# Two cross-attention layers with mixtures of experts on one Trainium2 core: the second wave's expert choices sorted into tiles through memory

## The chip, the cores and the metric

The kernel runs on one core of one Trainium2 chip. The metric is the device time of one execution in microseconds (us). The core has five engines with a queue of instructions each: TensorE (PE, its weight loads PEld), VectorE (DVE), ScalarE (ACT), GpSimd (POOL) and SyncE (SP). They run side by side and wait for each other by semaphores. Data moves between the chip's memory and the core's own memory by DMAs, which SP issues here.

## What is computed

The input is x: 8 batches of 128 tokens of 128 numbers, and a context of 77 rows for each batch. Four blocks follow each other, each of them gated and added to x:

```python
x = x + tanh(g_xattn[0]) * L0_xattn(layernorm(x), ctx, ...)   # 16 heads, quantised weights
x = x + tanh(g_ffn[0])   * L0_ffn(layernorm(x), router_w, w1, w2)
x = x + tanh(g_xattn[1]) * L1_xattn(layernorm(x), ctx, ctx, ...)
x = x + tanh(g_ffn[1])   * L1_ffn(layernorm(x), ...)          # weights mixed per batch

def L0_ffn(hidden, router_w, w1, w2):      # 1024 tokens, 8 experts, 128 -> 256 -> 128
    probs = softmax(hidden @ router_w)
    topk_w, topk_idx = top_k(probs, 2)     # two experts for each token
    topk_w = topk_w / topk_w.sum(-1)
    cw = zeros(T, 8).at[token, topk_idx].add(topk_w)
    h = silu(einsum('td,edf->etf', hidden, w1))
    y = einsum('etf,efd->etd', h, w2)      # every expert on every token
    return einsum('etd,te->td', y, cw)     # only two weights of each token are not zero
```

All numbers are 32-bit floats. The change concerns the second block, `L0_ffn`.

## The kernel before, in words

The 8 batches go in two **waves** of 4 batches (512 tokens). The first attention runs in 16 **steps**, one for each batch and half of the heads (`attention`, line 390 on PE, 869 on ACT, 1146 on DVE). In step i, PE computes scores for the exponentials of step i (`scores`, tile `ps_s`), scores for the row maxima of a later step (`scores_for_max`, tile `ps_a`, `AHEAD_A` steps ahead), turns finished maxima (`turn_maxima`, `TURN_M` steps ahead) and finished outputs (`oT`), and multiplies the exponentials of step i-1 by the values (`values`, line 374, tile `ps_o`). What else has to be done is hung onto a step by hand in `beside_layer0` and `beside_layer1`.

Behind the first attention the experts run **densely**: 16 rounds, n = 0 to 15, 8 experts for the first wave and then 8 for the second. A round is two products on PE: `hidden(n)` (4 instructions of 512 columns as the trace counts them) and `expert_out(n)` (16 of 128 columns, line 478). ACT applies silu between them (line 896), and DVE adds each result to x with its weight (`add_expert`, line 1268, 4 instructions), with weights that are zero for experts that a token has not chosen. `hidden` runs two rounds ahead. Between the rounds stands what prepares the second wave: its output projection (`turn_post0(1)`, `post0(1)`), its layer norm, its router (`route(1)` on PE and DVE, 13 small DVE instructions with a wait between each two), its weights (`route_weights(1)`), and what prepares the second attention: the first wave's queries (`turn_queries(1, 0)`, `queries(1, 0)`) and four `scores_for_max` with their maxima. The second wave's queries are made inside the second attention, in steps 0 to 2.

The second attention is like the first; in its later steps the output projection, the layer norm and the gate of the last block are done for groups of batches (`ENDS` names the steps). The last block mixes weights for each batch (`mix`) and ends with 8 stores.

Every engine runs its own list in the order in which the code writes it; no scheduler moves anything. PSUM banks go round in four rings: `t` and `o` with two banks each, `a` and `s` with one pair of banks each. SP issues all loads at the start, then 12 small copies that spread the second attention's values over `vm1` (line 683), then waits for the end.

## Time and profile before

| What | Value |
|---|---|
| time, median of 3 runs | 233.83 us (233.74 to 233.97) |
| profiled execution, its own time | 233.75 us |
| span of that execution in the trace | 231.9 us |
| PE busy | 216.2 us (93%) |
| DVE busy | 134.4 us (58%) |
| ACT busy | 108.5 us (47%) |
| POOL busy | 30.8 us (13%) |

The difference of 1.85 us between the execution's time and its span lies outside the trace. The profile has a page with the busy share of each engine, and views of the same trace: a timeline (each row a run of equal instructions with its start, its busy time, its engine and line, and in brackets how long the engine had stood idle before and what ended that), a table of busy times by stretches, a view of one line of the code, and groups of instructions. The busy time of a run of PE instructions ends with the drain of the last one, so that the next row can begin before the sum of start and busy time.

### The profile page before, as it was taken

The numbers are of one execution on the slowest core, as the hardware profiler recorded it, in microseconds if no ns is written. First come the engines' busy times: TensorE is split into PE (matmuls) and PEld (weight loads), VectorE is DVE, ScalarE is ACT, GpSimd is POOL, SyncE is SP. The second block draws the span as 40 slices with busy tenths as digits, with TensorE's granted clock in tenths as the row PEclk, the third lists the DMA queues.
The fourth block names the chain that finished last, engine by engine and source line by source line (L and its number), as shares of the span: only waits on it lengthen the run. The fifth ranks groups of instructions, "written<-read, shape, count | busy, mean of one in ns | idle before, by whom it ended". The sixth has DMA issues, their size and how long they took to land.

```text
span 231.9 us, 4790 instructions
## 1 busy us (share of the span) xinstructions
PE 216.2 (93%) x1818; PEld 161.3 (70%) x1818; DVE 134.4 (58%) x441; ACT 108.5 (47%) x234; POOL 30.8 (13%) x57
## 2 busy tenths in 40 slices
PE   0799999999997999999999998999999998999894
PEld 0674666766676576868685676656667776999894
DVE  4888865666969666573852438724555255455311
ACT  4787395453552553427185243344344645003362
POOL 0702000042203312020140000400010112040000
PEclk9999999999999999999999999999999999999999
DMA  6999400000000341000000000000000000020011
GB/s 187 335 408 427 175 3 0 0 3 0 3 0 4 24 27 7 0 0 3 1 0 3 0 0 0 4 0 3 0 3 1 3 0 0 4 90 3 11 34 48
DMA packets 15165, 10.51 MB, mean 45 GB/s; under 512 B 10799, under 2 KB 13983, under 8 KB 14632
## 3 DMA queue, kind: packets, MB, share of 16 engines
q1 hardware_dynamic: 15143, 10.22, 14.1%
q8 instruction: 15, 0.25, 0.4%
q14 instruction: 7, 0.05, 0.1%
HBM read 9.37 MB, written 0.53 MB: 43 GB/s over the span
## 4 chain that ended last, share of the span: by engine, by line
PE 79%; DVE 12%; ACT 2%; DMA 2%; issue 2%; POOL 1%; SPq 0%; ACTq 0%; DVEq 0%
PE ps_s L272 19%; PE ps_a L272 16%; PE ps_o L478 11%; PE ps_o L374 10%; PE ps_t L272 8%; PE ps_t L265 7%; PE ps_o L272 4%; PE ps_t L649 3%; DMA x<-in_x 2%; DVE st L1043 1%; DVE mx L1122 1%; DVE x L1268 1%; DVE lin L1108 1%; ACT lin L865 1%; PE ps_s L278 1%
## 5 line engine op out<-in xcount | busy, mean ns | idle before, releaser
L877 ACT ACTIVATE p<-ps_s 103x768 f32<-103x768 f32 x32 | 25.9, 811 | 33.4 <-PE ps_s L272 33.4
L1122 DVE TENSOR_REDUCE mx<-ps_a 128x8 f32<-128x616 f32 x31 | 24.7, 798 | 20.2 <-PE ps_a L272 19.9
L478 PEld LDWEIGHTS ps_o<-moe,p 128*128 128x128 f32 x256 | 30.6, 192 | 5.3 <-issue 5.1
L478 PE MATMUL ps_o<-moe,p 128*128 128x128 f32 x256 | 31.3, 276 | 0.3 <-DVE x L1268 0.3
L1268 DVE SCALAR_TENSOR_TENSOR x<-ps_o,cw,x 128x128 f32<-128x128 f32 x64 | 18.0, 344 | 19.0 <-PE ps_o L478 18.9
L374 PE MATMUL ps_o<-p,vm 103*36 103x128 f32 x384 | 27.1, 277 | 0.0
L374 PEld LDWEIGHTS ps_o<-p,vm 103*36 103x36 f32 x384 | 18.9, 112 | 7.1 <-issue 6.7
L1022 ACT ACTIVATE q<-ps_o,mb 128x128 f32<-128x128 f32 x32 | 9.1, 368 | 21.5 <-PE ps_o L272 14.9
L896 ACT ACTIVATE p<-ps_s 128x1024 f32<-128x1024 f32 x8 | 8.2, 1025 | 18.7 <-PE ps_s L272 18.7
L724 POOL TENSOR_SCALAR nin<-mv 128x4 f32<-128x4 f32 (+2 forms) x14 | 3.1, 223 | 103.1 <-DVE mv L1046 96.3
L725 POOL TENSOR_TENSOR rstd<-nin,neghalf 128x4 f32<-128x4 f32 (+3 forms) x17 | 15.5, 913 | 1.4
L272 PE MATMUL ps_s<-linT,moe 128*128 128x512 f32 x32 | 15.3, 599 | 0.0
L272 PE MATMUL ps_a<-linT,moe 128*128 128x512 f32 x32 | 15.1, 595 | 0.0
L896 ACT ACTIVATE p<-ps_a 128x1024 f32<-128x1024 f32 x8 | 8.2, 1025 | 14.1 <-PE ps_a L272 14.1
L272 PE MATMUL ps_s<-q,mw 64*103 64x128 f32 x192 | 14.5, 283 | 0.0
L272 PE MATMUL ps_s<-q,kblk 64*103 64x128 f32 x192 | 14.4, 282 | 0.0
L272 PEld LDWEIGHTS ps_s<-q,kblk 64*103 64x103 f32 x192 | 11.2, 165 | 3.3 <-issue 2.7
L272 PEld LDWEIGHTS ps_s<-q,mw 64*103 64x103 f32 x192 | 11.1, 165 | 2.3 <-issue 1.8
L272 PE MATMUL ps_a<-kblk,q 64*128 64x308 f32 x64 | 11.6, 439 | 0.8 <-DVE mx L1122 0.8
L272 PE MATMUL ps_a<-mw,q 64*128 64x308 f32 x60 | 11.2, 450 | 0.8 <-DVE mx L1122 0.8
L885 ACT ACTIVATE oT<-ps_o 128x256 f32<-128x256 f32 x16 | 6.2, 384 | 10.6 <-PE ps_o L374 10.6
L792 ACT ACTIVATE linT<-ps_t 128x512 f32<-128x512 f32 (+1 forms) x12 | 6.1, 506 | 7.6 <-PE ps_t L265 7.6
(180 smaller groups left out, 355.7 us busy)
## 6 DMA issues: line engine op xcount, KB each, us to landing
tw<-in_tw SPq DMA_DIRECT2D x2, 2048.0 KB, 14.7
moe<-in_moe SPq DMA_DIRECT2D x2, 1024.0 KB, 9.0
x<-in_x SPq DMA_DIRECT2D x1, 512.0 KB, 5.3
base<-in_base SPq DMA_DIRECT2D x2, 256.0 KB, 8.1
attn<-mb_row SPq DMA_DIRECT2D x1, 512.0 KB, 3.7
out<-x SPq DMA_DIRECT2D x8, 64.0 KB, 1.5
w<-in_w SPq DMA_DIRECT2D x1, 384.0 KB, 5.8
mw<-in_ctx SPq DMA_DIRECT2D x1, 308.0 KB
```

The costliest lines, as they stand in the source:

```text
L265: ins = pe.transpose(dst, src, ident[0:n, 0:n])
L272: ins = pe.matmul(out, lhsT, rhs, start=True, stop=True)
L374: ins = pe.matmul(o[64 * r:64 * r + VW, a * TOK:(a + 1) * TOK], vm[layer][:, b, c, a, r, :], p32[0:CH, n % PRING, r, c * TOK:(c + 1) * TOK ...
L478: ins = pe.matmul(p[:, k * D:(k + 1) * D], hT[:, n % 2, c, k * TOK:(k + 1) * TOK], moe2[:, n % E0, c, :], start=(c == 0), stop=(c == CK0 - 1))
L649: ins = pe.matmul(p[:, 0:D], uT[:, b % 2, c, :], mw[:, 1, b, c * D:(c + 1) * D], start=(c == 0), stop=(c == CK1 - 1))
L725: pool.tensor_tensor(rstd[0:p, i, 0:n], nin[0:p, i, 0:n], neghalf[0:p, 0:n], ALU.pow).then_inc(sem("rstd"), 1)
L877: act.activation(p32[0:CH, n % PRING, :, :], bank(key)[0:CH, :, 0:NC * TOK], ACT.Exp).then_inc(bank_free(key), 1)
L885: act.activation(oT[:, b % 2, :], bank(key)[:, 0:HALVES * TOK], ACT.Identity).then_inc(bank_free(key), 1)
L896: act.activation(hT[:, n % 2, :, :], bank(("h", n))[:, :, :], ACT.Silu).then_inc(bank_free(("h", n)), 1)
L1022: ins = act.activation(uT[:, b % 2, c, :], bank(("u", b))[:, c * TOK:(c + 1) * TOK], ACT.Gelu_apprx_tanh, bias=mb1[:, c, b:b + 1])
L1122: dve.tensor_reduce(mx[:, b % 3, a, :].rearrange("t (r c) -> t r c", r=SIDES)[:, :, 32:32 + HG], bank(key)[:, :, 0:KEYS].rearrange("t r (h ...
L1268: ins = dve.scalar_tensor_tensor(out=x[:, b, :], in0=bank(("y", n))[:, k * D:(k + 1) * D], scalar=cw[:, w, k, e:e + 1], in1=x[:, b, :], op ...
```

## The change

The first wave stays dense (8 rounds). Of the second wave only experts 0 and 1 stay dense (`DENSE = 2`, so `EXPERTS` is 10 rounds). The choices of the other six experts are sorted:

- `count_slots` (PE) and `place_slots` (DVE, 15 small instructions) work out for each token and each of its two choices a row number in a list that is sorted by expert, each expert's part rounded up to whole tiles of 128 rows. 13 tiles hold any outcome (512 x 2 / 128 + 6 - 1). Choices of experts 0 and 1 get rows behind the list. `tile_u` names the expert of each tile.
- POOL scatters the second wave's normed tokens (4 batches, each twice) into `slots_in` in the chip's memory: 8 indirect DMAs of 128 rows of 512 bytes.
- SP loads the two weight matrices of each tile's expert (256 KB a tile): it reads the expert's number into a register (TENSOR_LOAD) and issues a DMA whose address depends on it. 9 buffers; the other 4 loads come when tiles 0 to 3 are done. Behind the first 9 it loads the sorted rows (`tile_x`), in three DMAs, which wait for all scatters.
- Each tile is turned (PE, then a DVE copy), goes through `tile_hidden`, silu (ACT) and `tile_out`, and a second DVE copy puts it into `tile_y`, from where SP stores it into `slots_out`. On PE the three stages of successive tiles interleave.
- POOL, when all 13 stores have landed, gathers each token's two rows from `slots_out`: 8 indirect DMAs, 4 for each half of the wave. `add_back` (DVE) adds them to x with their weights, in steps 3 and 6 of the second attention (`Q1_BACK`); the second wave's queries are now made in two halves in steps 4, 5, 8 and 9.

Besides, the second wave's output projection, norm and router move up by two to three rounds, one of the two `values_by_key` products moves from the end of the first attention to its step 8, and the second attention takes the first one's order: maxima turned ahead of the next `scores_for_max`, three steps ahead in place of four. The two weight arrays of the experts are joined into one (`moe`), and loads of `sorter` (constants) and two DMAs that clear `slots_in` and part of `slots_out` join the loads at the start.

The core of the diff (a line of "..." marks what is left out):

```diff
-EXPERTS = WAVES * E0
+DENSE = 2
+EXPERTS = E0 + DENSE
+TILES = 2 * WB * TOK // 128 + E0 - DENSE - 1
+SLOTS = TILES * 128
+ROWS_ALL = SLOTS + 2 * WB * TOK
+T_JS = 128
+T_ASIDE = T_JS + TILES
+T_ALL = T_ASIDE + 2 * WB * DENSE
+TBUF, TGROUPS = 9, [0, 4, 9, TILES]
+TROWS = [0, 5, 10, TILES]
...
-AHEAD_A = [3, 4]
-TURN_M = [1, 2]
+AHEAD_A = 3
+TURN_M = 1
...
+V1_MAKE = 8
...
+Q1_BACK, Q1_TURN, Q1_MAKE = [3, 6], [4, 8], [5, 9]
...
-                    if layer == 0:
-                        turn_maxima_of(layer, i)
+                    turn_maxima_of(layer, i)
                     if layer == 0 and i == Q0_MAKE:
                         queries(0, 1)
-                    if i + AHEAD_A[layer] < STEPS:
-                        scores_for_max(layer, i + AHEAD_A[layer])
-                    if layer:
-                        turn_maxima_of(layer, i)
+                    if layer and i in Q1_MAKE:
+                        queries_half(Q1_MAKE.index(i))
+                    if i + AHEAD_A < STEPS:
+                        scores_for_max(layer, i + AHEAD_A)
...
+            def tile_turn(j):
+                if j in TROWS:
+                    pe.wait_ge(sem(f"tile_rows{TROWS.index(j)}"), 16)
+                turn(("txT", j), "t", lambda p: [(p[:, 0:128], tile_x[:, j, :], 128)])
+            def tile_hidden(j):
+                wait_read(pe, ("txT", j))
+                if j in TGROUPS:
+                    g = TGROUPS.index(j)
+                    pe.wait_ge(sem(f"tile_weights{g}"), 16 * (TGROUPS[g + 1] - j))
+                product(("th", j), "as"[j % 2],
+                        lambda p: [(p[:, c, 0:128], tile_w[j % TBUF][:, c * 128:(c + 1) * 128],
+                                    linT[:, WT + 128 * (j % WB):WT + 128 * (j % WB + 1)]) for c in range(CK0)])
+            def tile_out(j):
+                wait_read(pe, ("th", j))
+                p = open_bank(pe, ("ty", j), "o")
+                for c in range(CK0):
+                    ins = pe.matmul(p[:, 0:D], hT[:, j % 2, c, 0:128],
+                                    tile_w[j % TBUF][:, F0 + c * D:F0 + (c + 1) * D], start=(c == 0),
+                                    stop=(c == CK0 - 1))
+                ins.then_inc(bank_full(("ty", j)), 1)
...
+                if i == V1_MAKE:
+                    values_by_key(0)
                 if i == POST_STEP + 7:
-                    values_by_key(0)
+                    values_by_key(1)
                 if i == POST_STEP + 8:
+                    idle_products(1)
                     turn_experts_half(0)
-                    values_by_key(1)
+                    idle_products(2)
...
-                if n == E0 + 3:
-                    scores_for_max(1, 0)
-                if n == E0 + 5:
-                    scores_for_max(1, 1)
+                if n == 1:
+                    turn_post0(1)
+                if n == 3:
+                    turn_experts(1)
                 if n + AHEAD < EXPERTS:
                     hidden(n + AHEAD)
-                if n == 2:
-                    turn_post0(1)
+                if n == 1:
+                    post0(1)
                 if n == 3:
-                    post0(1)
-                if n == 5:
-                    turn_experts(1)
-                if n == 6:
                     route(1)
-                if n == E0 + 1:
-                    turn_queries(1, 0)
-                if n == E0 + 2:
-                    queries(1, 0)
-                if n >= EXPERTS - 2:
-                    scores_for_max(1, n - EXPERTS + 4)
-                if n == EXPERTS - 2:
+                if n == 4:
+                    count_slots()
+            idle_products(2)
+            turn_queries(1, 0)
+            idle_products(3)
+            queries(1, 0)
+            idle_products(2)
+            for j in range(TILES + 2):
+                if j < TILES:
+                    tile_turn(j)
+                if 1 <= j <= TILES:
+                    tile_hidden(j - 1)
+                if j >= 2:
+                    tile_out(j - 2)
+                if j in (4, 7, 10):
+                    scores_for_max(1, (j - 4) // 3)
+                if j == 9:
                     turn_maxima(1, 0)
             for name in ("gate1", "gate2", "tb"):
                 pe.wait_ge(sem("loaded_" + name), 16)
             def beside_layer1(i):
-                if i == 1:
-                    turn_queries(1, 1)
-                if i == 2:
-                    queries(1, 1)
+                if i in Q1_TURN:
+                    turn_queries_half(Q1_TURN.index(i))
...
+            def tile_weights(j):
+                g = [k for k in range(3) if TGROUPS[k] <= j][-1]
+                e = sp.value_load(tile_u[0:1, j:j + 1], min_val=0, max_val=E0 - 1)
+                sp.dma_start(tile_w[j % TBUF], io["moe"][bass.ds(e, 1), :, :].rearrange("e p f -> p (e f)")).then_inc(
+                    sem(f"tile_weights{g}"), 16)
+            sp.wait_ge(sem("slots_cleared"), 16)
+            sp.wait_ge(sem("aside_cleared"), 16)
+            sp.wait_ge(sem("tile_experts"), 1)
+            for j in range(TBUF):
+                tile_weights(j)
+            sp.wait_ge(sem("scattered"), 16 * 2 * WB)
+            for g in range(3):
+                j, j1 = TROWS[g], TROWS[g + 1]
+                sp.dma_start(tile_x[:, j:j1, :], slots_in[128 * j:128 * j1, :].rearrange("(j p) d -> p j d", p=128)
+                             ).then_inc(sem(f"tile_rows{g}"), 16)
+            for j in range(TILES):
+                if j + TBUF < TILES:
+                    wait_full(sp, ("ty", j))
+                    tile_weights(j + TBUF)
+                wait_read(sp, ("ty", j))
+                sp.dma_start(slots_out[128 * j:128 * (j + 1), :], tile_y[:, j, :]).then_inc(sem("tiles_stored"), 16)
...
+            inverse_root(("rms0", 1))
             routed(0)
-            for n in range(EXPERTS):
-                if n == 0:
-                    inverse_root(("rms0", 1))
-                if n == 3:
-                    inverse_root(("moe", 1))
-                if n == 6:
-                    routed(1)
-                if n == E0 - 1:
-                    inverse_root(("q1", 0))
-                if n == E0 + 4:
-                    add_bias(0)
-            inverse_root(("q1", 1))
+            inverse_root(("moe", 1))
+            routed(1)
+            pool.wait_ge(sem("slot_rows"), 1)
+            pool.wait_ge(sem("slots_cleared"), 16)
+            for pick in range(2):
+                for k in range(WB):
+                    pool.indirect_dma_start(
+                        slots_in, bass.IndirectOffsetOnAxis(slot_u[:, pick * WB + k:pick * WB + k + 1], 0),
+                        lin[:, 1, k, :], None).then_inc(sem("scattered"), 16)
+            inverse_root(("q1", 0))
+            add_bias(0)
+            pool.wait_ge(sem("aside_cleared"), 16)
+            pool.wait_ge(sem("tiles_stored"), 16 * TILES)
+            for half in range(2):
+                for k in range(2 * half, 2 * half + 2):
+                    for pick in range(2):
+                        pool.indirect_dma_start(
+                            mid[:, pick, k, :], None, slots_out,
+                            bass.IndirectOffsetOnAxis(slot_u[:, pick * WB + k:pick * WB + k + 1], 0)).then_inc(
+                                sem(f"gathered{half}"), 16)
+            for half in range(2):
+                inverse_root(("q1h", half))
             add_bias(1)
...
+            def add_back(half):
+                dve.wait_ge(sem(f"gathered{half}"), 16 * 4)
+                for pick in range(2):
+                    for k in range(2 * half, 2 * half + 2):
+                        ins = dve.scalar_tensor_tensor(out=x[:, WB + k, :], in0=mid[:, pick, k, :],
+                                                       scalar=mm[:, 5 + pick, k:k + 1], in1=x[:, WB + k, :],
+                                                       op0=ALU.mult, op1=ALU.add)
+                    link(ins)
+                statistics(("q1h", half), lambda k: x[:, WB + 2 * half + k, :], 2)
+            def queries_norm_half(half):
+                normalise(("q1h", half), lambda k: lin[:, 1, 2 * half + k, :],
+                          lambda k: x[:, WB + 2 * half + k, :], 2).then_inc(sem("lin_q1"), 1)
...
+                if n == 1:
+                    experts_statistics(1)
+                    experts_norm(1)
                 if n == 3:
-                    experts_statistics(1)
+                    route(1)
+                    dve.tensor_tensor(seen[:, 0:WB, :], oh1, oh2, ALU.add).then_inc(sem("seen"), 1)
                 if n == 4:
-                    experts_norm(1)
-                if n == 6:
-                    route(1)
-                if n == 7:
+                    place_slots()
                     route_weights(1)
                 if n == E0 - 1:
                     queries_start(0)
                 if n == E0:
                     queries_norm(0)
-                if n == E0 + 3:
-                    maxima(1, 0)
-                if n == E0 + 5:
-                    maxima(1, 1)
-                if n == EXPERTS - 2:
+            for j in range(TILES + 2):
+                if j < TILES:
+                    tile_turned(j)
+                if j >= 2:
+                    tile_done(j - 2)
+                if j in (4, 7, 10):
+                    maxima(1, (j - 4) // 3)
+                if j == 9:
                     shift_queries(1, 0)
-                if n >= EXPERTS - 2:
-                    maxima(1, n - EXPERTS + 4)
-            queries_start(1)
             def beside_layer1(i):
-                if i == 0:
-                    queries_norm(1)
+                if i in Q1_BACK:
+                    add_back(Q1_BACK.index(i))
+                if i - 1 in Q1_BACK:
+                    queries_norm_half(Q1_BACK.index(i - 1))
```

What stands in PE's queue where the experts end and the second attention begins, before (`ps_o<-moe,p` is `expert_out`, `ps_a<-kblk,q` is `scores_for_max`, `ps_s<-q,kblk` is `scores`):

```order
L478 MATMUL ps_o<-moe,p 128x128 x8
L272 MATMUL ps_a<-kblk,q 128x308 x2
L272 MATMUL ps_s<-linT,moe 128x512 x2
L478 MATMUL ps_o<-moe,p 128x128 x8
L272 MATMUL ps_a<-kblk,q 128x308 x2
L265 MATMUL ps_t<-const,mx 128x128 x2
L478 MATMUL ps_o<-moe,p 128x128 x8
L272 MATMUL ps_a<-kblk,q 128x308 x2
L272 MATMUL ps_s<-q,kblk 103x128 x6
```

And in the changed kernel, from the last dense round on (`ps_t<-const,y` turns a tile, `ps_a<-linT,mw` and `ps_s<-linT,mw` are `tile_hidden`, `ps_o<-mw,p` is `tile_out`):

```order
L529 MATMUL ps_o<-moe,p 128x128 x16
L315 MATMUL ps_s<-ones 128x128 x2
L302 MATMUL ps_t<-const,lin 128x128 x4
L315 MATMUL ps_s<-ones 128x128 x3
L309 MATMUL ps_t<-linT,w 128x512 x2
L315 MATMUL ps_s<-ones 128x128 x2
L302 MATMUL ps_t<-const,y 128x128 x2
L309 MATMUL ps_a<-linT,mw 128x128 x2
L302 MATMUL ps_t<-const,y 128x128
L309 MATMUL ps_s<-linT,mw 128x128 x2
L564 MATMUL ps_o<-mw,p 128x128 x2
```

The first wave's queries, which stood among the dense rounds, now stand alone between the last dense round and the first tile.

POOL's queue behind the second wave's router, before (the pairs L724 and L725 are an inverse root for a layer norm, L737 adds a bias to x):

```order
L730 TENSOR_TENSOR ediff<-euler,gap 128x4 [waits gap]
L724 TENSOR_SCALAR nin<-mv 128x4 [waits variance]
L725 TENSOR_TENSOR rstd<-nin,neghalf 128x4 [waits pool_chain]
L737 TENSOR_TENSOR x<-x,tgbo 128x512 [waits tgbo,lin_q1]
L724 TENSOR_SCALAR nin<-mv 128x4 [waits variance]
L725 TENSOR_TENSOR rstd<-nin,neghalf 128x4 [waits pool_chain]
L737 TENSOR_TENSOR x<-x,tgbo 128x512 [waits tgbo,lin_q1]
```

And in the changed kernel:

```order
L854 TENSOR_TENSOR ediff<-euler,gap 128x4 [waits gap]
L898 DMA slots_in<-lin,slot_u 2688x128 [waits slots_cleared,slot_rows]
L898 DMA slots_in<-lin,slot_u 2688x128 x7
L848 TENSOR_SCALAR nin<-mv 128x4 [waits variance]
L849 TENSOR_TENSOR rstd<-nin,neghalf 128x4 [waits pool_chain]
L861 TENSOR_TENSOR x<-x,tgbo 128x512 [waits tgbo,lin_q1]
L909 DMA mid<-slots_out,slot_u 128x128 [waits tiles_stored,aside_cleared]
L909 DMA mid<-slots_out,slot_u 128x128 x7
L848 TENSOR_SCALAR nin<-mv 128x2 [waits variance]
L849 TENSOR_TENSOR rstd<-nin,neghalf 128x2 [waits pool_chain]
```

The inverse root of the first wave's query norm now stands behind 8 scatters, and that of the second wave's first half behind 8 gathers.

SP's queue in the changed kernel from the last of the nine early weight loads on (before, SP waits there for the last block; `mw` holds the tiles' weights and results, `y` the sorted rows):

```order
L790 DMA mw<-in_moe 128x512
L802 DMA y<-slots_in 128x5x128 [waits scattered]
L802 DMA y<-slots_in 128x5x128
L802 DMA y<-slots_in 128x3x128
L789 TENSOR_LOAD tile_u [waits full_o1]
L789 ISA x2
L790 ISA
L790 DMA mw<-in_moe 128x512
L809 DMA slots_out<-mw 128x128 [waits free_o1]
L789 TENSOR_LOAD tile_u [waits full_o0]
```

The sorted rows stand behind all nine early weight loads, and each of the four late weight loads behind a finished tile and the store of the tile before it.

## Rows read from the trace of the kernel before

**Rows 1.** Busy times by stretches (start:end length, busy us and count by engine, PEclk, DMA):

```profile
77.70:142.60 64.90, 64.60 (x371) 46.18 (x372) 37.02 (x149) 29.53 (x49) 6.94 (x9) 1.00 0.07 5
216.00:231.90 15.90, 12.19 (x105) 11.76 (x104) 3.32 (x9) 6.86 (x24) 0.00 (x0) 0.97 0.12 34
```

**Rows 2.** Timeline of PE: start us, busy us, line, tile, count; experts and attention:

```profile
77.56 1.96 PE L272 MATMUL ps_a<-linT,moe 128*128 128x512 f32 x4
...
112.31 1.95 PE L478 MATMUL ps_o<-moe,p 128*128 128x128 f32 x16
...
115.81 1.95 PE L478 MATMUL ps_o<-moe,p 128*128 128x128 f32 x16
...
142.69 0.82 PE L272 MATMUL ps_s<-q,kblk 64*103 64x128 f32 x12
```

**Rows 3.** Timeline of PE at the end of the first attention:

```profile
71.99 1.10 PE L272 MATMUL ps_t<-w,y1T 128*77 128x128 f32 x8
...
74.44 0.44 PE L265 MATMUL ps_t<-const,lin 128*128 128x128 f32 x2 [1.07 <-DVE lin L1108]
```

**Rows 4.** Timeline of DVE: router, norm, quantisation of the second wave:

```profile
77.81 0.19 DVE L1233 COPY logit<-ps_t 128x32 f32<-128x32 f32 x1 [1.50 <-PE ps_t L272]
...
80.59 1.13 DVE L1193 SCALAR_TENSOR_TENSOR mid<-mid,rstd,rows 128x128 f32<-128x128 f32 x4
...
84.03 1.13 DVE L1268 SCALAR_TENSOR_TENSOR x<-ps_o,cw,x 128x128 f32<-128x128 f32 x4
88.51 0.16 DVE L1057 TENSOR_TENSOR am<-amax,rstd 128x4 f32<-128x4 f32 x1 [3.35 <-POOL rstd L725]
...
91.22 2.28 DVE L1268 SCALAR_TENSOR_TENSOR x<-ps_o,cw,x 128x128 f32<-128x128 f32 x8
```

**Rows 5.** Timeline of DVE: statistics and norm of the first wave's queries:

```profile
114.45 0.86 DVE L1043 BATCH_NORM_STATS2 st<-x 128x6 f32<-128x128 f32 x4
...
117.21 1.12 DVE L1108 TENSOR_SCALAR lin<-x,mv,rstd 128x128 f32<-128x128 f32 x4 [0.32 <-POOL rstd L725]
```

**Rows 6.** Timeline of all engines: single 128-row tiles of the last group:

```profile
193.06 0.33 PE L265 MATMUL ps_t<-const,lin 128*128 128x128 f32 x1 [0.30 <-DVE lin L1108]
...
194.40 0.29 DVE L1293 COPY linT<-ps_t 128x128 f32<-128x128 f32 x1 [0.42 <-PE ps_t L265]
...
194.82 0.46 PE L272 MATMUL ps_o<-linT,gate 128*128 128x128 f32 x2 [0.23 <-DVE linT L1293]
...
195.37 0.37 ACT L913 ACTIVATE mid<-ps_o,gatec 128x128 f32<-128x128 f32 x1 [0.21 <-PE ps_o L272]
```

**Rows 7.** Timeline of SP's DMA issues (busy is the issue alone):

```profile
9.51 0.90 SPq L657 DMA_DIRECT2D tw<-in_tw x2
...
200.81 0.30 SPq L688 DMA_DIRECT2D mb_row<-mb x1
202.05 0.34 SPq L690 DMA_DIRECT2D attn<-mb_row x1
```

**Rows 8.** View of line 683, issue of one copy, ns min/median/max:

```profile
L683 SPq DMA_DIRECT2D vm<-vm x12: 776/858/1802, 73.8 to 85.4; - x12
```

**Rows 9.** View of line 693, the 8 stores of 64 KB:

```profile
DMA to landing us min/median/max: 1.5/1.5/2.8
```

**Rows 10.** Timeline of POOL: the bias addition:

```profile
147.94 1.27 POOL L737 TENSOR_TENSOR x<-x,tgbo 128x512 f32<-128x512 f32 x1 [1.23 <-DVE lin L1108]
```

**Rows 11.** Timeline of PE: two steps of the first attention, then two of the second:

```profile
51.62 0.91 PE L272 MATMUL ps_s<-q,mw 64*103 64x128 f32 x12
...
56.83 0.76 PE L272 MATMUL ps_t<-w0q,y 128*103 128x64 f32 x6
57.52 0.91 PE L272 MATMUL ps_s<-q,mw 64*103 64x128 f32 x12
...
155.43 0.91 PE L272 MATMUL ps_s<-q,kblk 64*103 64x128 f32 x12
...
160.44 0.91 PE L272 MATMUL ps_s<-q,kblk 64*103 64x128 f32 x12
```

198 lines of the change are left out of this document (152 added, 46 removed).

## Prediction

> **What bounds the kernel now.** The first view to read is the table of busy times by stretches. From 77.7 to 142.6 us, the dense experts, PE is busy for 64.60 of 64.90 us, DVE for 37, ACT for 30, POOL for 7 [rows 1]: PE's queue alone sets this stretch. The timeline then gives its unit: the same product starts at 112.31 and, one expert later, at 115.81, so a dense expert costs 3.50 us [rows 2]. It is 32 blocks of 128 columns (16 instructions of 128 and 4 of 512), so a block costs 0.109 us. The experts begin at 77.56 and the second attention's first scores at 142.69 [rows 2]. Behind 142.69 the change removes nothing; whatever comes later there is lost.
>
> **What is removed and what PE does instead.** Six dense experts go: 6 x 3.50 = -21.0 us. Thirteen tiles come, each 5 blocks (one turn, two for `tile_hidden`, two for `tile_out`): 13 x 5 x 0.109 = +7.1 us. `count_slots` is 5 blocks, +0.55. One of four `scores_for_max` moves into the second attention (0.7 us, back later). `values_by_key(0)` moves into step 8 of the first attention, where PE runs without a gap: its row is busy for 1.10 us, about 1.0 without the drain. At its old end nothing is gained, because PE waits 1.07 us there for DVE's `lin` anyway [rows 3]: +1.0. By PE's work alone, then, the gain would be about 12 us. The rest of this part is what stands in its way: tiles are short chains, not a dense stream, and they hang on five passes through other queues.
>
> **When the tiles can start, by PE.** Shift 142.69 by +1.0 - 21.0 + 0.55 - 0.7: 122.5. Three `scores_for_max` and a turn of maxima (2.4 us) now stand among the tiles, so the tiles would start at 120.1. The queries of the first wave now stand alone, and PE must wait for ACT between their turn and their product: I add 0.8, a turn and a copy [rows 6], since seven idle products are no progress. **120.9.**
>
> **By the sorting chain.** `hidden(0)` starts at 77.56 + 1.0 = 78.6. Ahead of the second wave's router now stand four `expert_out` and six `hidden`, five experts' worth (17.5), and 24 blocks (projection, two turns, router: 2.6): logits at 98.7. DVE must have fed it: from 77.81 the router takes 2.78 us, from 80.59 scaling and weights 3.44, from 88.51 quantisation 2.71 [rows 4]. In the new order the quantised rows are ready near 87 and PE asks for them at 87.3; the norm (2.8 us from statistics, [rows 5]) near 95.3, asked for at 95.6. Both just hold, and I price them at nothing; a DVE that is 0.5 us later costs PE 0.5. Router 2.78 and `seen` 0.2: 101.7. PE counts after its round: 102.9. Thirteen router instructions took 2.78, 0.21 each [rows 4], so eleven of `place_slots` give the rows at **105.4** and four more the experts at **106.3**.
>
> *POOL's scatters.* No indirect DMA is in this trace. A plain issue on SP takes 0.30 to 0.45 us [rows 7]; the copies in many small pieces 0.78 to 1.80, median 0.86 [rows 8], one after another about 1.04. An indirect one also handles each row by itself, so I take the latter: 1.04, bounds 0.45 and 1.80. Eight: POOL is free at 113.7, the last lands 1.5 later [rows 9], 115.2. Queued behind them is the inverse root of the first wave's query norm, which DVE and then PE wait for. Its statistics are ready near 114.0 and DVE wants it after its ninth `add_expert`, near 116.2; the root takes about 1.2, so the scatters are hidden up to 1.2 us each. Above that each 0.1 costs 0.8.
>
> *SP's weight loads.* A register load is not in the trace either. Bounds: nothing beyond the issue, and the round trip of 4 KB through memory, 202.05 - 200.81 = 1.24 [rows 7]. A word from the core's own memory is nearest to the trip, somewhat shorter: 0.85, plus an issue of 0.45 [rows 7]: 1.3 a tile, nine 11.7, done at 118.0. The Trainium skill (DMA: Bandwidth & Descriptors, Latency and other measured facts) states a floor of about 600 ns for such a load; no run here shows it yet. By it the nine would end at 115.8 and the sum would be about 1 us lower. Behind the nine stand the sorted rows: five tiles are 320 KB, and 64 KB land in 1.5 to 2.8 [rows 9], so I take 2.8: **120.8**. PE's 120.9 and this meet: the tiles start at 120.9.
>
> **The tile loop.** Links of a tile [rows 6]: turn 0.33, DVE copy 0.29, two blocks 0.46, ACT 0.37, then 0.46 and 0.29 again, with 0.04 to 0.13 between them. A tile takes some 2.5 us, and three are on the way. On PE an iteration issues 0.55. But from `tile_hidden`'s last issue to `tile_out` of that tile lie 0.2 drain, 0.09, 0.37 and 0.1, so PE waits; and DVE makes two copies in order. Both give 0.70; I take 0.72. Fill 1.2, 13 x 0.72 = 9.4, three maxima of 0.85 on DVE, 0.4 for the turn of maxima, tail 0.5: 14.1, to 135.0. The weights of tiles 9 to 12 come late: SP waits for tile 0 (123.2), then makes four loads of 1.3 with three stores between: 129.8, landed at 131.5, while PE asks at 130.1: +1.4. First scores at about **136.3** against 142.69: **-6.4**.
>
> **The way back, paid in the second attention.** (a) The thirteenth `scores_for_max`: +0.7. (b) Turning maxima first: two steps of the first attention take 57.52 - 51.62 - 0.69 (the extra product, 57.52 - 56.83) = 5.21, two of the second 160.44 - 155.43 = 5.01 [rows 11]; 0.2 for each of six pairs, +1.2. (c) The last tile is stored at 136.3 + 0.3 + 1.5 = 138.1; eight gathers of 1.04 keep POOL until 146.4, and the first four have landed by 144.3. DVE reaches `add_back(0)` at the end of step 3, 136.3 + 4 x 2.6 = 146.7 less a little: the rows are there. But `add_back` (2.0), POOL's root (0.9) and the norm (0.6) then follow each other, and PE asks for the result one step (2.2) later: +1.2. DVE waits in that time too, and its maxima with it. (d) `scores_for_max` now directly follows the product that makes its queries, with ACT's copy between: +0.4. (e) In step 7 DVE waits for POOL's bias addition, 1.27 [rows 10], which before was long done; of its delay I take +0.5, bounds 0 and 1.5. Sum: +4.0. POOL's free time of 146.4 has a slack of 1.6 against DVE's statistics, so gathers too are hidden up to 1.2 us each, and above cost 0.8 for each 0.1.
>
> **Sum.** -6.4 + 4.0 = -2.4 on the execution's own 233.75 us (span 231.9 and 1.85 outside it): **231.4 us.** That execution is 0.08 below the median of 233.83, which changes nothing.
>
> **Rivals.** *Slow indirect DMAs (slower).* The scatters and the gathers stand in POOL's queue ahead of the two norms that PE waits for. Above 1.2 us each, both groups cost: 1.6 us for each 0.1. The gain of 2.4 is gone at about 1.35. At 1.6 the time is 231.4 + 6.2 = 237.6, at the highest row, 1.80 [rows 8], 241. For it: an indirect DMA has 128 addresses to work out, on an engine that takes 1.27 to add 128x512 numbers [rows 10]; against it: the median row is 0.86. The Trainium skill (DMA: Bandwidth & Descriptors, Anatomy of one DMA) gives some 2 us fixed for each DMA from GpSimd, most of it the confirmation of the write; if that overlaps, as the same page has it, POOL is held for less, and the forecast stands; if POOL were held for it, the time would be beyond 241. No run here shows which.
>
> *SP is the bound (slower).* With 1.24 for a register load, nine loads end at 121.5 and the rows land at 124.3, +3.4; the late four cost another 1.2: 236.
>
> *A lower clock (slower).* Tiles leave PE waiting for a quarter of the time. The trace's only stretch below full clock, 0.97, is the last one, where PE is busy for 12.19 of 15.90 [rows 1], so this speaks weakly. At 1.2 GHz the issue of an iteration doubles, 0.72 becomes about 1.15: 15 x 0.43 = +6, 238. By the Trainium skill (TensorE: Matmul & The Clock Gate, Part 1) idle PE time lowers the clock; the row agrees as far as it goes.
>
> *Waits that vanish (faster).* If (c), (d) and (e) are covered by what DVE and PE have in hand, and cheaper loads take away the 1.4 before tile 9: 231.4 - 3.5 = 227.9.
>
> **How the numbers follow.** A median of this kernel can be told from no change at about 0.2%, 0.47 us. The forecast (229 to 234) has 0.47, of which 0.10 lies within 0.2% of before; waits that vanish 0.18; slow indirect DMAs 0.22; SP 0.08; the clock 0.05. Faster: 0.37 + 0.18 = 0.55; same 0.10 and a little of the slower ones, 0.11; slower 0.34. The range takes in the vanished waits, 227.0, and indirect DMAs up to about 1.65 us, 238.5; beyond it lie the worst of the slow cases and a better tile loop than I can see.
>
> **What would show it.** Right: the tiles start near 121 with PE, POOL and SP ready within a microsecond of each other; an iteration of 0.7; a wait of PE ahead of `tile_hidden(9)`; first scores of the second attention near 136; PE waiting for `lin` in step 4. Wrong: POOL's DMAs above 1.2 us each or a register load above 1; a granted clock below 1 between 115 and 136; or a wait that I priced at nothing, DVE's feed of PE in rounds 1 to 4.

## The result, and the profile after

The changed kernel takes 239.87 us (median of four runs, 238.83 to 243.09) against 233.9 for the kernel before, a ratio of 1.0237 [1.0190, 1.0284]: 5.5 us slower by that ratio, where 2.4 faster was forecast. The longest execution, with a lower mean clock (0.979), is left out of the ratio. The profiled execution took 239.3, with a span of 237.5 against 231.9. Its landmarks against those of the prediction:

| landmark | predicted | measured | off by |
|---|---|---|---|
| first dense expert | 78.6 | 79.06 | +0.5 |
| rows of the sort ready / experts ready | 105.4 / 106.3 | 106.1 / 107.0 | +0.7 |
| first tile turned | 120.9 | 122.93 | +2.0 |
| first scores of the second attention | 136.3 | 142.38 | +6.1 |
| end of the span, against before | -2.4 | +5.6 | +8.0 |

So 2 of the 8 us arise before the tiles, 4.05 in the tile loop (19.45 from the first turn to the first scores, where 15.4 were forecast), and the rest behind it: 1.9 up to the end of the span, 2.2 up to the last scores. The row of the tiles in the table of busy times by stretches (columns as in [rows 1]), and that of the step that contains the queries of the first half:

```profile
123.00:142.40 19.40, 17.44 (x134) 14.69 (x132) 9.10 (x29) 6.08 (x15) 0.00 (x0) 1.00 0.38 98
157.00:161.00 4.00, 3.95 (x22) 2.57 (x23) 0.42 (x1) 1.83 (x4) 0.00 (x0) 0.62 0.00 0
```

PE is busy for 17.44 of 19.40 us of the tiles: the loop is work of PE, not a chain with gaps. The second row has a granted clock of 0.62. In the timeline of PE (start, busy, line, tile, count; in brackets the wait and who ended it) some rounds of the loop look like this; L302 is a tile's turn, `mw` on `ps_a`/`ps_s` its `tile_hidden`, L564 its `tile_out`, `kblk` a product for maxima:

```profile
127.48 0.79 PE L309 MATMUL ps_a<-kblk,q 64*128 64x308 f32 x4
128.21 0.33 PE L302 MATMUL ps_t<-const,y 128*128 128x128 f32 x1
129.27 0.68 PE L309 MATMUL ps_a<-linT,mw 128*128 128x128 f32 x4 [0.73 <-DVE mx L1270]
129.79 0.61 PE L564 MATMUL ps_o<-mw,p 128*128 128x128 f32 x4
130.23 0.27 PE L302 MATMUL ps_t<-const,y 128*128 128x128 f32 x1
130.34 0.61 PE L309 MATMUL ps_s<-linT,mw 128*128 128x128 f32 x4
130.79 0.61 PE L564 MATMUL ps_o<-mw,p 128*128 128x128 f32 x4
131.24 0.27 PE L302 MATMUL ps_t<-const,y 128*128 128x128 f32 x1
131.34 0.61 PE L309 MATMUL ps_a<-linT,mw 128*128 128x128 f32 x4
```

From 130.34 to 131.34 a round takes 1.00 us, without a wait. `tile_hidden` and `tile_out` are two products each in the code and **x4** each here, so a tile has 1 + 4 + 4 = 9 rows of 128 columns, 0.98 us at the 0.109 of a dense expert's row. And at 129.27 PE waits 0.73 us for DVE's maximum: the product for maxima ahead of it holds the bank that this tile needs. The loop has two such waits.

Behind the loop, the timeline of PE around the end of step 4 of the second attention, and of DVE and PE in steps 8 and 9:

```profile
153.62 0.85 PE L426 MATMUL ps_o<-p,vm 103*36 103x128 f32 x12
156.74 0.69 PE L302 MATMUL ps_t<-const,lin 128*128 128x128 f32 x2 [2.27 <-DVE lin L1256]
157.36 1.61 PE L309 MATMUL ps_s<-q,kblk 64*103 64x128 f32 x12
...
170.89 0.48 DVE L1317 SCALAR_TENSOR_TENSOR x<-ps_t,tg,x 128x256 f32<-128x256 f32 x1 [1.39 <-POOL x L861]
172.21 0.80 DVE L1270 TENSOR_REDUCE mx<-ps_a 128x8 f32<-128x616 f32 x1
...
173.11 0.41 PE L302 MATMUL ps_t<-const,mx 128*128 128x128 f32 x2 [0.74 <-DVE mx L1270]
```

PE waits 2.27 us for the normalised rows; the scores behind the wait take 1.61 instead of 0.91, so the clock is at its lower level (1.2 GHz). Later DVE waits 1.39 for POOL's bias addition, and PE then 0.74 for DVE.

### The profile page after: what moved, and what is told of

Its sections match the earlier page's. It is cut to its first block, busy times and chain, and to the rows that moved or that the text cites. A ratio compares the mean times of both kernels' runs of the same rounds, so it can differ in the third digit from the quotient of the medians.

```text
span 237.5 us, 5047 instructions
## 1 busy us (share of the span) xinstructions
PE 216.0 (91%) x1849; PEld 164.8 (69%) x1849; DVE 140.5 (59%) x470; ACT 108.6 (46%) x244; POOL 47.1 (20%) x76
## 4 chain that ended last, share of the span: by engine, by line
PE 65%; DVE 15%; POOL 8%; issue 5%; DMA 3%; ACT 2%; SPq 0%; ACTq 0%; DVEq 0%; POOLq 0%
PE ps_s L309 15%; PE ps_a L309 14%; PE ps_o L426 8%; PE ps_t L309 7%; PE ps_t L302 7%; PE ps_o L529 4%; PE ps_o L309 4%; POOL slots_in L898 3%; POOL mid L909 3%; PE ps_t L743 3%; DMA x<-in_x 2%; PE ps_o L564 2%; DVE lin L1256 2%; DVE mx L1270 2%; DVE st L1191 2%
## 5 line engine op out<-in xcount | busy, mean ns | idle before, releaser
L529 PEld LDWEIGHTS ps_o<-moe,p 128*128 128x128 f32 x160 | 19.0, 192 | 2.9 <-issue 2.6
L529 PE MATMUL ps_o<-moe,p 128*128 128x128 f32 x160 | 19.5, 276 | 0.0
L848 POOL TENSOR_SCALAR nin<-mv 128x2 f32<-128x2 f32 (+2 forms) x15 | 3.2, 214 | 68.5 <-DVE mv L1194 60.7
L309 PE MATMUL ps_s<-q,kblk 64*103 64x128 f32 x192 | 15.2, 292 | 0.5 <-ACT p L1015 0.5
L1279 DVE TENSOR_TENSOR q<-ps_t,q 128x256 f32<-128x256 f32 x16 | 6.8, 424 | 13.2 <-PE ps_t L302 13.0
L930 ACT ACTIVATE linT<-ps_t 128x256 f32<-128x256 f32 (+1 forms) x13 | 6.3, 483 | 16.0 <-PE ps_t L302 15.9
L1414 DVE SCALAR_TENSOR_TENSOR x<-ps_o,cw,x 128x128 f32<-128x128 f32 x40 | 11.3, 346 | 3.3 <-PE ps_o L529 3.2
L909 POOL DMA_INDIRECT mid<-slots_out,slot_u x8 | 7.7, 967 | 26.6 <-DMA slots_out<-mw 24.5
L302 PE MATMUL ps_t<-const,lin 128*128 128x128 f32 x40 | 7.7, 297 | 4.6 <-DVE lin L1256 4.6
L309 PE MATMUL ps_a<-linT,moe 128*128 128x512 f32 x20 | 9.5, 597 | 0.0
```

The source lines that it names most:

```text
L302: ins = pe.transpose(dst, src, ident[0:n, 0:n])
L309: ins = pe.matmul(out, lhsT, rhs, start=True, stop=True)
L529: ins = pe.matmul(p[:, k * D:(k + 1) * D], hT[:, n % 2, c, k * TOK:(k + 1) * TOK], moe2[:, n % E0, c, :], start=(c == 0), stop=(c == CK0 - 1))
L909: pool.indirect_dma_start(mid[:, pick, k, :], None, slots_out, bass.IndirectOffsetOnAxis(slot_u[:, pick * WB + k:pick * WB + k + 1], 0)).t ...
L1414: ins = dve.scalar_tensor_tensor(out=x[:, b, :], in0=bank(("y", n))[:, k * D:(k + 1) * D], scalar=cw[:, w, k, e:e + 1], in1=x[:, b, :], op ...
```

## The experiments

**Is a round of the loop bound by PE's rows, or by the chain of copies?** Half of each tile's products left out:

```diff
-  ... for c in range(CK0)])              # tile_hidden, and the same in tile_out
+  ... for c in range(1)])
```

> The changed kernel, but each tile multiplies only one of the two halves of its expert's hidden layer (one product in the first step and one in the second are left out, so the rows of the sorted experts are wrong by half). A tile then shows 5 rows of 128 columns on PE, the number that the prediction used, and not 9. Block count theory (the fp32 product of 128 columns is two rows in the trace, PE issues 9 x 0.109 = 0.98 us per tile and is the bound): the iteration falls from 1.00 to about 0.72, which the chain of copies then sets, the stretch from the first tile's turn to the second attention's first scores from 19.45 to about 15.8, and the time by 3.5 us from that of the changed kernel, to about 236. Rival (the chain of turn, copy, product, copy, or the bank that tiles share with the maxima, sets the iteration; PE's issue fits in it): the iteration stays at 0.95 to 1.00, the time within 1 us of the changed kernel's 239.3.

Measured 238.87 us (238.28 to 239.81), ratio 1.022: next to nothing gained, as the rival had it. But the rounds did get short. PE's timeline shows the turn of tile 10 at 133.27, where the changed kernel has it at 135.67, and then this, with the row of the stretch behind it:

```profile
133.27 0.27 PE L302 MATMUL ps_t<-const,y 128*128 128x128 f32 x1
135.51 0.46 PE L309 MATMUL ps_s<-linT,mw 128*128 128x128 f32 x2 [1.97 <-issue]
135.81 0.56 PE L564 MATMUL ps_o<-mw,p 128*128 128x128 f32 x2
136.30 1.40 PE L309 MATMUL ps_a<-kblk,q 64*128 64x308 f32 x4
...
136.00:142.70 6.70, 6.01 (x22) 4.19 (x21) 2.38 (x7) 2.24 (x5) 0.00 (x0) 0.50 0.11 31
```

At 135.51 PE has waited 1.97 us for the weights of tiles 9 to 12 (the profile names no releaser; those four landings are what this product waits for beside the copy): the wait that the prediction put at 1.4. Behind it the clock is at half for 6.7 us. To separate these from the rounds, each of the last four tiles was given a semaphore of its own:

```diff
-TBUF, TGROUPS = 9, [0, 4, 9, TILES]
+TBUF, TGROUPS = 9, [0, 4, 9, 10, 11, 12, TILES]
```

> The kernel with half of each tile's products (the same part left out), in which the last four tiles wait each for its own weights and not for those of all four. Theory (with 5 rows a tile the iteration is about 0.7 us, and what ate the gain in the run before was the wait of 1.97 us for the last weights and the half clock of 6.7 us behind it): no wait ahead of the tenth tile, full clock through the loop, first scores of the second attention near 138.5 instead of 142.4, the time some 4 us below the changed kernel's in executions with full clock at the end of the first attention, 235.3. Rival (the loop's end is set by something else, such as the copies or the stores): first scores stay at or above 141.

234.98 us (ten runs), ratio 1.0034 [1.0012, 1.0056]; from the first turn (123.48) to the first scores (139.25) it is 15.77 us. The prediction's 15.4 contain 1.4 for the late weights, which nobody waits for here, so 14.0 is what this compares with. A round of it without a product for maxima takes 0.8, where 0.72 was forecast:

```profile
129.41 0.39 PE L309 MATMUL ps_s<-linT,mw 128*128 128x128 f32 x2
129.77 0.49 PE L564 MATMUL ps_o<-mw,p 128*128 128x128 f32 x2
130.10 0.27 PE L302 MATMUL ps_t<-const,y 128*128 128x128 f32 x1
130.21 0.39 PE L309 MATMUL ps_a<-linT,mw 128*128 128x128 f32 x2
```

So four rows of nine are worth 3.7 us of the loop (19.45 less 15.77); in the first run this could not be seen in the time, because a wait and the clock took its place.

**The bank that the maxima share with the tiles.**

```diff
-                if j in (4, 7, 10):
+                if j in (5, 7, 11):          # PE and DVE alike
```

> The changed kernel, but the three products for maxima among the tiles are issued at rounds 5, 7 and 11 instead of 4, 7 and 10, so that each is followed by a tile of the other bank and DVE has a round to read the bank. Theory (two waits of PE of 0.73 us stand ahead of a tile's first product because that product needs the bank which DVE's maximum is still reading): both go, waits of about 0.2 for ACT's read ahead of the products may come in their place, the loop falls from 19.45 to about 18.3, the time by 1.1 us. Rival (the waits only take up slack: the late weights of tiles 9 to 12, or the last copies, end the loop anyway): the loop stays at 19.4 and a wait shows elsewhere.

238.3 us (237.29 to 239.63); the loop is 18.50 instead of 19.45. Both waits of 0.73 are gone, waits of 0.18, 0.18 and 0.46 for ACT stand in their place: so the loop is 0.95 shorter, and nothing else takes that back.

**The clock behind PE's wait in step 4.** Nine idle products (products whose result nobody reads) ahead of the turn:

```diff
                 if i in Q1_TURN:
+                    if i == Q1_TURN[0]:
+                        wait_read(pe, ("S1", i))
+                        idle_products(9)
                     turn_queries_half(Q1_TURN.index(i))
```

> The changed kernel with nine idle products on PE in step 4 of the second attention, ahead of the turn of the first half's normalised rows, where PE waits 2.27 us for them; nine take about 2.0 us. Theory (the wait is what brings the granted clock down from 2.4 to 1.2 GHz for the 4 us behind it, where the scores take 1.61 instead of 0.91 and the queries 1.43): the clock stays up, the wait is nearly filled, and 1.5 to 1.8 us of the time go. Rival (the clock falls there for another reason, or the idle products only delay the turn): the rows behind it stay at half clock or the turn comes later, the time is the same or up to 0.5 us longer.

PE's timeline:

```profile
154.40 2.27 PE L315 MATMUL ps_s<-ones 128*128 128x128 f32 x18
156.73 0.44 PE L302 MATMUL ps_t<-const,lin 128*128 128x128 f32 x2
157.10 0.91 PE L309 MATMUL ps_s<-q,kblk 64*103 64x128 f32 x12
```

The turn comes at the same time (156.73 and 156.74), the clock stays up, and the scores of step 6 start at 161.39 instead of 162.73: 1.34 us. But one trace against one is not enough here. The wait, 1.94 to 2.43 us long, stands uncovered in seven profiled executions of this study; behind it the clock fell in four (the changed kernel and three of its variants), and stayed up in three, in the second run above for one:

```profile
153.78 0.44 PE L302 MATMUL ps_t<-const,lin 128*128 128x128 f32 x2 [2.43 <-DVE lin L1256]
154.15 0.91 PE L309 MATMUL ps_s<-q,kblk 64*103 64x128 f32 x12
```

Where idle products fill it, it stayed up in all three profiled executions. So at this place the fall was seen only behind the open wait, and not each time; what decides it is not shown. The four runs here are 237.9, 237.95, 241.28 and 242.23, the first two with a mean clock of 1.00 and the others of 0.984: another 3 us come and go. The next run shows a place where that happens; no trace of these two executions shows theirs.

**What the moved values cost.** The kernel before with `values_by_key(0)` in step 8 and `values_by_key(1)` a step earlier:

```diff
+                if i == 8:
+                    values_by_key(0)
                 if i == POST_STEP + 7:
-                    values_by_key(0)
+                    values_by_key(1)
                 if i == POST_STEP + 8:
+                    idle_products(1)
                     turn_experts_half(0)
-                    values_by_key(1)
+                    idle_products(2)
```

> The kernel before, with the values of the first four sequences of the second layer made in step 8 of the first attention and those of the other four one step earlier, in the places that the change gives them, and the idle products that it puts in their stead; nothing else. Prediction's step (+1.0, since PE has no gap in step 8 and waits for the norm at the old place anyway): 234.8 to 235.0, the granted clock 1.00 throughout. Rival (the products also kept the clock up at the end of the first attention, where the changed kernel shows half clock in some executions): about 234.8 in some executions and some 3 us more in others, with rows at half clock from the router on.

One execution took 234.92, the other three 238.28 to 238.58 with a mean granted clock of 0.983. PE's timeline of one of those, and the line of the page with the granted clock:

```profile
77.72 1.57 PE L273 MATMUL ps_t<-router,linT 128*128 128x8 f32 x8 [0.45 <-ACT linT L796]
79.14 3.76 PE L273 MATMUL ps_a<-linT,moe 128*128 128x512 f32 x4
82.69 2.96 PE L273 MATMUL ps_s<-linT,moe 128*128 128x512 f32 x4
...
PEclk9999999999999689999999999999999999999998
```

`hidden(0)` takes 3.76 instead of 1.96 [rows 2]. Ahead of it PE waits 0.84 and 0.25 for the norm and 0.45 for ACT's copy, with only short idle products between, where the kernel before has a product of 1.04 us. So the move costs 1 us in every execution and, in three of four, some 3.4 more: the prediction saw the first and not the second. The waits do not bring the fall each time: of the eight profiled executions that have all three of them, `hidden(0)` runs at half clock in three (3.76 us here, in the bias run and in the gathers run below) and at full clock in five, the changed kernel's own among them (1.96). In the four traces with the waits filled or the product back it is at full clock.

The reverse, the changed kernel with both groups of values at their old places:

> The changed kernel with the values of the second layer (both groups of four sequences) made where the kernel before makes them, at the end of the first attention, and without the idle products that the change put there. Theory (their move cost 0.9 us in step 8, and took from the end of the first attention the products that kept the clock up there): hidden(0) starts 0.9 earlier than in the changed kernel, near 78.2, no execution shows half clock at the router, 238.3 in nearly every execution (the half clock of step 6 of the second attention is still in it). Rival (the executions of over 240 us have another cause): some executions are still 3 us longer than the others, with half clock at the router.

`hidden(0)` starts at 77.99 instead of 79.06, of which 0.17 was there already at the third product for maxima (21.29 and 21.46): 0.9 for the move. In the profiled execution the clock is full throughout; the other three (238.42 to 240.31) have mean clocks of 0.993 and 0.985, and no trace shows where, so the rival's long executions aren't excluded for this kernel. In the three kernels at the end, which also fill or remove the wait of step 4, no execution is under 0.998.

**The bias wait.**

```diff
-                        if m == 0:
-                            dve.wait_ge(sem("bias_added"), WAVES)
+                        if m in (0, 2):
+                            dve.wait_ge(sem("bias_added"), 1 + m // 2)
```

> The changed kernel, but DVE waits for the bias addition of the second four sequences where their residual is first added (third group), not at the first group, which needs the first four alone. Theory (the prediction's step (e) was priced at 0.5 and costs 2.8: DVE waits 1.39 us for POOL's addition in step 8, its maxima and the shift behind it come late, PE waits 0.74 and 0.32 and the interval between the scores of steps 9 and 10 is 5.7 us instead of 2.9): DVE's wait goes, that interval falls to about 3.9 (the second half's queries are still made in it), the time by 1.5 to 2.8 us. Rival (the interval is long because the queries of the second half are made in it and follow each other through ACT): the time falls by less than 0.5.

The time, 241.95 (239.06 to 243.14), tells nothing, since the profiled execution has `hidden(0)` at half clock (3.76 us). The trace does: DVE's wait and PE's two are gone, and the scores of steps 9 and 10 start at 175.15 and 179.81, 4.66 apart instead of 5.68. That is 1.0, below the 1.5 to 2.8 that I expected of it. Of the 1.8 that stay above the 2.88 of the kernel before, 1.3 are PE's time for the second half's queries, moved there.

**Gathers.** Only four of the eight, those of the first choice:

> The changed kernel, but only the rows of each token's first choice are gathered back (four indirect DMAs on POOL instead of eight; the rows of the second choice are left out, so what is added for it is stale). Theory (POOL's queue is not what PE waits for in step 4 of the second attention: DVE's statistics are ready 0.4 us before POOL is free of the eight gathers, and the chain of adding back, root and norm does the rest): PE's wait falls from 2.27 to about 1.85, the time by 0.4. Rival (the prediction's slow indirect DMAs: the gathers, 1.26 us each, hold the norm): POOL is free 5 us earlier, the wait falls below 0.7 and the time by 1.6 or more.

238.99 us (237.62 to 242.05). PE's and POOL's timelines:

```profile
159.55 0.44 PE L302 MATMUL ps_t<-const,lin 128*128 128x128 f32 x2 [1.94 <-DVE lin L1256]
...
157.86 0.19 POOL L848 TENSOR_SCALAR nin<-mv 128x2 f32<-128x2 f32 x1 [4.77 <-DVE mv L1194]
```

POOL idles for 4.77 us and PE still waits 1.94: the chain of adding back, root and norm on DVE and POOL is the wait, the queue of gathers 0.33 of it. The slow-DMA rival falls for the gathers.

**The order of the second attention**, alone, in the kernel before (three products ahead, maxima turned first):

> The kernel before with the second attention in the order that the change gives it: maxima turned ahead of the scores for the next maxima, three products ahead instead of four, so that the fourth stands inside the attention. Prediction's terms (a) and (b): (a) is only moved here, out of the dense stretch into the attention, and (b) costs 0.2 us for each of six pairs of steps: 235.0. Rival (the order costs nothing, since PE has work queued in either order): 233.9 to 234.2, equal intervals between the scores of the steps.

234.83 (ten runs), ratio 1.0026 [1.0012, 1.0040]: +0.6 us (0.8 between the medians), half to two thirds of (b)'s 1.2. Its trace agrees: from the first to the last scores of the second attention it is 43.95 us instead of 42.46, and the stretch from `hidden(0)` to the first scores is 0.64 shorter, which is (a), the product that moved. That leaves 0.85 for (b). The rival of no cost falls.

**Everything together.** First the edits above, with the wider cover (4, 3 and 3 idle products) at the end of the first attention instead of the old places of the values:

> The changed kernel with all the edits that helped or are expected to: maxima in rounds 5, 7 and 11; the bias wait at the third group; nine idle products in step 4 of the second attention; each of the last four tiles waiting for its own weights alone; and 4, 3 and 3 idle products instead of 1, 2 and 1 around the turns at the end of the first attention, where PE waits 0.85, 0.25 and 0.45 us. Theory (the single gains add up: 0.8 for the maxima, 1.35 for the clock in step 6, 1.0 for the bias; the half clock at the router, in some executions, goes): 237.5 - 3.2 = 234.3 of span, near 236 with little scatter; still 2 us slower than before, since tiles of 9 rows, the way to them and the way back cost what they cost. Rival (what is gained is lost again in the next wait): 238 or more.

236.15 (235.76 to 236.47), ratio 1.0088: the single gains add up. Then with the values back, and the clearing DMAs and the sorting table late:

> The kernel with all edits that helped (maxima in rounds 5, 7 and 11; bias wait at the third group; nine idle products in step 4 of the second attention; own weights for each of the last four tiles), with the second layer's values back at the end of the first attention, and with the loading of the sorting table behind the other loads and the two clearing DMAs of 0.8 and 1 MB behind the copies of the values, so that neither lies in the first 35 us. Theory (the changed kernel is 0.5 us late by 23 us because its clearing DMAs and the sorting table share the queues there): 236.15 - 0.9 - 0.5 = 234.7. Rival (the 0.5 at the start has another cause): 235.2.

235.53, nearer to the rival. Two things are mixed in the 0.5 us at the start, of which these are the rows of the third product for maxima, in the kernel before and in the changed one:

```profile
20.85 0.79 PE L272 MATMUL ps_a<-mw,q 64*128 64x308 f32 x4 [0.44 <-DVE mx L1122]
...
21.46 0.79 PE L309 MATMUL ps_a<-mw,q 64*128 64x308 f32 x4 [1.04 <-DVE mx L1270]
```

Where the second of these products starts differs between executions of either kernel (18.79 to 19.57). But from the second to the third it is 1.99, 1.99 and 2.11 us in the three traces of the kernel before and its variants, and 2.29 to 2.47 in all eleven of the changed kernel and its variants. So 0.2 to 0.5 us go with the change. The clearing and the table are not the cause, since this run has them late and still takes 2.46; the cause stays open.

Last, two edits against waits that are left. In step 5 the turn stands behind work that needs nothing of it, and SP loads the rows behind five weights, not nine. The two idle products ahead of the first tile are left out, and each tile waits for its own weights alone:

```diff
+                    if layer and i == Q1_TURN[0]:          # Q1_TURN is [5, 8]
+                        values(layer, i - LAG)
+                        turn_queries_half(0)
+                        wait_read(pe, ("S1", i))
+                        idle_products(2)
                     if layer and i in Q1_MAKE:
...
-            for j in range(TBUF):
+            for j in range(FIRST):                         # 5
                 tile_weights(j)
             sp.wait_ge(sem("scattered"), 16 * 2 * WB)
...
+            for j in range(FIRST, TBUF):                   # behind the three row loads
+                tile_weights(j)
```

> The kernel of the run before with two more edits. In step 5 of the second attention PE issues the scores, the turned maxima and the values product of that step ahead of the turn of the normalised rows, instead of waiting at the end of step 4 behind idle products; and SP loads the weights of five tiles, then the sorted rows, then the weights of the others, so that the rows don't queue behind 2.3 MB of weights, with the two idle products ahead of the first tile left out. Theory (the wait of 2.27 us in step 4 is order, not POOL; the rows' landing, 4 us behind their issue, is queueing): the steps from 4 to 6 take 7.7 instead of 9.1 us, the first tile starts 0.5 us earlier, 233.0. Rival (PE waits elsewhere for the same chain of adding back, root and norm; the rows are bound by the scatters): 234.5 or more.

233.39 us (ten runs, 232.97 to 233.80), ratio **0.9975 [0.9964, 0.9987]**: 0.6 us faster than the kernel before, a small gain but clear of the noise. PE's timeline of step 5, and what SP waits for ahead of the rows:

```profile
153.32 0.41 PE L303 MATMUL ps_t<-const,mx 128*128 128x128 f32 x2 [0.25 <-DVE mx L1273]
153.66 0.85 PE L427 MATMUL ps_o<-p,vm 103*36 103x128 f32 x12
154.50 0.44 PE L303 MATMUL ps_t<-const,lin 128*128 128x128 f32 x2
...
SPq L804 <- DMA slots_in<-lin,slot_u: 4.8, 1, 4.8
```

The wait for `lin` is gone; the scores of steps 4 and 6 start at 150.03 and 157.76, 7.73 apart (9.12 in the run before, 10.47 in the changed kernel). The first tile is turned 43.6 us behind the first dense expert instead of 44.2 in the run before. The rows are now issued when the last scatter has landed (SP waits 4.8 us for it), so that part of the rival is true; but they land early enough, and PE's first turn waits for nothing.

## Why the prediction was wrong

**PE's work in a tile** is the step that failed, and the largest term: it was too small by the factor 9/5. The prediction counted a dense expert in rows of the trace (32 blocks of 0.109) and a tile in products of the code (5). In the trace a fp32 product of 128 columns is two rows, a turn one: 9 rows. [rows 6] had it in view, a single product of `ffn_gate` with "x2" that I took for two. Thirteen tiles are 12.8 us of PE, not 7.1, and `count_slots` is ten rows, 1.04 us, not 0.55. With 1.46 for the two waits on the shared bank, which it did not see, and less the weights' wait of 1.4, which the longer rounds hid, that makes the loop's 4.05: 13 x (1.00 - 0.72) = 3.6, + 1.5, - 1.4, and 0.3 that I can't assign. With the prediction's own count of rows and no wait for weights the loop took 15.77 where it has 14.0: again the 1.5 of the shared bank and 0.3 besides, so its idea of the chain was sound but for that bank.

**The start of the tiles**, +2.0: 0.5 from the first microseconds, 0.5 from `count_slots`, 0.76 of PE waiting for the first wave's norm behind the scatters, and 0.3 that I can't assign. The timelines of POOL and PE, the timeline of SP's weight loads, the view of the register loads, and SP's wait for the scatters:

```profile
114.42 0.96 POOL L898 DMA_INDIRECT slots_in<-lin,slot_u  x1 [0.30 <-issue]
115.69 0.96 POOL L898 DMA_INDIRECT slots_in<-lin,slot_u  x1 [0.30 <-issue]
116.72 0.19 POOL L848 TENSOR_SCALAR nin<-mv 128x4 f32<-128x4 f32 x1
...
119.32 0.66 PE L302 MATMUL ps_t<-const,lin 128*128 128x128 f32 x4 [0.76 <-DVE lin L1256]
...
108.16 10.03 SPq L790 DMA_DIRECT2D mw<-in_moe  x9
...
L789 SPq TENSOR_LOAD <-tile_u x13: 272/283/474, 107.2 to 130.4; - x13
...
SPq L802 <- DMA slots_in<-lin,slot_u: 0.7, 1, 0.7
```

One scatter holds POOL for 1.27 us, not 1.04. By the prediction's own rule (0.8 us for each 0.1 above 1.2) that is 0.56. The rival of slow indirect DMAs was therefore true in a small size. From the first to the ninth issue of SP's weight loads there are eight steps, and the ninth issue itself takes 0.35 of the 10.03 us: 1.21 a load, where 1.3 were forecast. The ninth is issued by 118.2, forecast 118.0, so the rival that SP is the bound fell. SP then waits 0.7 us for the last scatter, which ends 2.2 us behind POOL's part in it (1.5 in the forecast); the rows are issued at 118.88, and the first five tiles' take 3.7 us, not 2.8, and land 0.3 before PE's first turn. In the last run, where five weight loads and not nine stand ahead of them, the same rows take 3.0, which points to queueing for part of the 3.7. The Trainium skill (DMA: Bandwidth & Descriptors, Latency and other measured facts) has a floor of about 600 ns for a register load. The trace does not agree: the row of the load itself is 0.28 us in the median of 13; with the working of the address and the gaps behind it, 0.86 pass up to the issue (1.21 less 0.35).

**The way back**, +4.0 forecast and 6.2 measured between the first and the last scores. (a) 0.64, as priced. (b) 0.6 to 0.85, not 1.2. (c) a wait of 2.27 instead of 1.2, and in this execution 1.34 for the clock behind it, which the prediction did not have there. (d) no wait to be seen. (e) 1.0 instead of 0.5, inside its bounds.

**The clock rival** had 0.05 and the wrong place: in the tiles, where PE is busy for 17.44 of 19.40 us, the granted clock is 1.00. It fell behind the wait of 2.27 us, in step 5, and in some executions at the router.

**DVE's feed of PE in rounds 1 to 4**, priced at nothing, held: no wait of PE from 79 to 103 us (24.00 of 24.00 us busy). `values_by_key(0)` was 0.9 for 1.0, with the clock at the router as a second price that was not seen.

Two sums of the rivals are a little low by their own rules: 1.6 us for each 0.1 make 6.4 at 1.6 us, not 6.2, and four late loads that take 0.39 longer make 1.6, not 1.2. Neither bears on the result.

## What to carry to other kernels

Count added and removed work in one unit, and take it from the trace: the "xN" of a group against the loop in the code gives the rows per product, and a term that is priced in the one and subtracted in the other is wrong by that factor. Where a run that takes work away gains nothing, look in its trace for the wait and the clock that took the place before dropping the theory. Ask of an edit that empties PE's wait not only what it saves: here the moved product cost 1 us, and the clock behind the waits that it left open another 3.4 in three executions of four.

## What was not expected of the hardware

The granted clock does not follow PE's waits alone. Behind a wait of 1.94 to 2.43 us at the same place it fell to half for 3 to 4 us in four profiled executions and not at all in three. Behind waits of 0.84, 0.25 and 0.45 us close together it fell in three profiled executions of eight, and in the kernel before with the moved values that comes with 3.4 us of loss. Behind 1.97 us it stayed at half for 6.7 us. And two kernels with the same start can differ by 0.7 us at the third product for maxima (20.85 and 21.56), so a landmark is best read against an earlier one of the same trace: only so do the 0.2 to 0.5 us show that this change costs there.
